# Gate logits from x transposed and attention's output, with x1 made in one VectorE instruction

## What was changed

Instead of transposing the normed x1, the logits are made in two parts that add up in PSUM: a transposed copy of x, which the host passes in (`xt`) and SyncE loads tile by tile, times a gate with its mean taken out (`gc[:, 0]`), and attention's output in the layout before it is turned back (`on`) times the same gate scaled by the attention gate (`gc[:, 1]`). The logits lack the division by the deviation, so it multiplies the difference of the two best logits instead. GpSimd adds the scaled bias to x ahead of time (`add_bias`), and VectorE makes x1 in place in one instruction. The logits of a tile are made four steps earlier (c = 4t + 7 instead of 4t + 11), those of tile 6 in the last step and those of tile 7 behind it.

```diff
+            sp.dma_start(xt[:], xtin[0]).then_inc(S["xt_in"], 16)
...
+            def load_xt(t):
+
+                sp.wait_ge(S["lgp_done"], t)
+                sp.dma_start(xt[:], xtin[t]).then_inc(S["xt_in"], 16)
...
+                if c == 12:
+                    sp.wait_ge(S["rows_clear"], 16 * E)
+                    sp.dma_start(zero[:], xtin[NT - 1]).then_inc(S["xt_last"], 16)
+                if c % 4 == 0 and c >= 12:
+                    load_xt((c - 8) // 4)
+
+            load_xt(NT - 2)
...
-            def finish_tile(t):
-
+            def add_bias(t):
+
+                pool.wait_ge(S["gbv_done"], 1)
+                pool.wait_ge(S["xn_done"], t + 1)
+                nc.gpsimd.tensor_scalar(x_sb[:, t * L:(t + 1) * L], x_sb[:, t * L:(t + 1) * L], gbv[:, 0:1], None,
+                                        ALU.add).then_inc(S["xp_done"], 1)
+
+            def inverse_root(t):
+
+                v, y, u = newton[:, 0:1], newton[:, 1:2], newton[:, 2:3]
                 pool.wait_ge(S["x2_aggr"], t + 1)
...
-                nc.gpsimd.tensor_copy(x_sb[:, t * L:(t + 1) * L], att[:])
-                nc.gpsimd.tensor_copy(mv2[:, t, :], pair2[:]).then_inc(S["x1_kept"], 1)
-
-            def inverse_root(t):
-
-                v, y, u = newton[:, 0:1], newton[:, 1:2], newton[:, 2:3]
-                pool.wait_ge(S["x1_kept"], t + 2)
...
+            add_bias(0)
+            add_bias(1)
+            for k in range(NT - 2):
+                inverse_root(k)
+                layernorm_out(k)
                 if k + 4 < NT:
                     t = k + 4
                     pool.wait_ge(S["proj_done"], 4 * t - 4)
                     pool.wait_ge(S["v_done"], t - 1)
                     nc.gpsimd.tensor_copy(cxr[:, t % 2, :], cx_sb[:, t * L:(t + 1) * L]).then_inc(S["cxr_done"], 1)
-                if k >= 2:
-                    place(k - 2)
-                    if k == 2:
+                choose(k)
+                if k >= 1:
+                    place(k - 1)
+                    if k == 1:
                         pool.wait_ge(S["rows_clear"], 16 * E)
-                    send_rows(k - 2)
-                if 1 <= k < NT - 2:
-                    choose(k - 1)
-                if k == 4:
-                    send_codes(0)
-                if k == 5:
-                    send_codes(1)
+                    send_rows(k - 1)
+                add_bias(k + 2)
+                if k >= 4:
+                    send_codes(k - 4)
...
+                t = (c - 7) // 4
+                if c % 4 == 3 and t >= 0:
                     act.wait_ge(S["lgp_done"], t + 1)
                     new = 2 if t >= 1 else 1
...
-            act.wait_ge(S["rank_done"], 1)
-            nc.scalar.copy(lgr[:, NT - 2, 1, :], ps_rank_five).then_inc(S["lgr_done"], 1)
-            act.wait_ge(S["rT_done"], 1)
-            nc.scalar.copy(xnT[:], ps_turn_six).then_inc(S["xnT_done"], 1)
             root(4, slice(NT - 1, NT))
-            act.wait_ge(S["lgp_done"], NT - 1)
-            nc.scalar.copy(lgr[:, NT - 2, 0, :], ps_lg[:, 0, :]).then_inc(S["lgr_done"], 1)
-            act.wait_ge(S["rT_done"], 2)
-            nc.scalar.copy(xnT[:], ps_turn_last).then_inc(S["xnT_done"], 1)
             weights(2)
...
+            def centre_gate():
+
+                dve.wait_ge(S["gsum_kept"], 1)
+                dve.wait_ge(S["casts_done"], 2)
+                for k in range(2):
+                    V.scalar_tensor_tensor(out=gc[:, 0, k, :], in0=lgr[:, NT, 0, :], scalar=2.0 / L, in1=gate_sb[:, k, :],
+                                           op0=ALU.mult, op1=ALU.add).then_inc(S["gatec_done"], 1)
+                dve.wait_ge(S["gatec_done"], 2)
+                V.tensor_scalar(gc[:, 1], gc[:, 0], gt[:, 0:1], None, ALU.mult).then_inc(S["gatec_done"], 1)
...
-                    if tile == 0:
-                        dve.wait_ge(S["gates_done"], 1)
-                    reach(dve, "x1_kept", 2, p, tile + 1)
-                    V.tensor_scalar(att[:], ps_t, bv_sb, gt[:, 0:1],
-                                    ALU.add, ALU.mult).then_inc(S["att_done"], 1)
-                    if tile >= 1:
-                        V.tensor_copy(xnT[:], ps_turn).then_inc(S["xnT_done"], 1)
+                    reach(dve, "xp_done", 2, p, tile + 1)
+                    x1 = x_sb[:, tile * L:(tile + 1) * L]
+                    V.scalar_tensor_tensor(out=x1, in0=ps_t, scalar=gt[:, 0:1], in1=x1, op0=ALU.mult,
+                                           op1=ALU.add).then_inc(S["x1_done"], 1)
...
-                if c % 4 == 3 and is_tile(tile):
-                    reach(dve, "att_done", 2, p, tile + 1)
-                    V.tensor_tensor(att[:], x_tile(p, tile, x_sb), att[:], ALU.add).then_inc(S["x1_done"], 1)
...
-                V.tensor_tensor(diff[:, a:end], top8[:, a:end, 1], top8[:, a:end, 0],
-                                ALU.subtract).then_inc(S["diff_done"], 1)
+                dve.wait_ge(S["xn2_done"], end)
+                link(V.tensor_tensor(diff[:, a:end], top8[:, a:end, 1], top8[:, a:end, 0], ALU.subtract))
+                V.tensor_tensor(diff[:, a:end], diff[:, a:end], rstd1[:, a:end], ALU.mult).then_inc(S["diff_done"], 1)
...
-            V.tensor_scalar(std1[:, six:t], pair2[:, 1:2], EPS, None, ALU.add).then_inc(S["xn_eps"], 1)
-            top_two(NT - 3)
-            add_picks(NT - 3)
+            V.tensor_scalar(std1[:, six:t], mv2[:, six, 1:2], EPS, None, ALU.add).then_inc(S["xn_eps"], 1)
+            top_two(six)
+            add_picks(six)
+            place(six, ps_rank_six)
...
-            dve.wait_ge(S["x1_kept"], NT)
-            dve.wait_ge(S["xn2_done"], NT - 1)
-            V.tensor_scalar(att[:], ps_t, bv_sb, gt[:, 0:1], ALU.add, ALU.mult).then_inc(S["att_done"], 1)
-            dve.wait_ge(S["att_done"], NT)
-            V.tensor_tensor(x_sb[:, t * L:], x_sb[:, t * L:], att[:], ALU.add).then_inc(S["x1_done"], 1)
+            dve.wait_ge(S["xp_done"], NT)
+            V.scalar_tensor_tensor(out=x_sb[:, t * L:], in0=ps_t, scalar=gt[:, 0:1], in1=x_sb[:, t * L:], op0=ALU.mult,
+                                   op1=ALU.add).then_inc(S["x1_done"], 1)
...
-            deviations(4, t, NT)
-            V.tensor_scalar(cx_sb[:, t * L:], x_sb[:, t * L:], mv2[:, t, 0:1], rstd1[:, t:],
-                            ALU.subtract, ALU.mult).then_inc(S["xn2_done"], 1)
-            top_two(six)
-            add_picks(six)
-            place(six, ps_rank_six)
...
             add_picks(t)
+            deviations(4, t, NT)
+            V.tensor_scalar(cx_sb[:, t * L:], x_sb[:, t * L:], mv2[:, t, 0:1], rstd1[:, t:],
+                            ALU.subtract, ALU.mult).then_inc(S["xn2_done"], 1)
+            place(t, ps_rank_last)
             differ(2)
-            place(t, ps_rank_last)
             weigh(2)
...
-            def turn_x(t, out):
-
-                pe.wait_ge(S["xn2_done"], t + 1)
+            def logits_x(t, out):
+
+                pe.wait_ge(S["gatec_done"], 3)
+                if t < NT - 1:
+                    pe.wait_ge(S["xt_in"], 16 * (t + 1))
+                else:
+                    pe.wait_ge(S["xt_last"], 16)
+                turned = xt if t < NT - 1 else zero
                 for k in range(2):
-                    ins = nc.tensor.transpose(out[:, k * P:(k + 1) * P],
-                                              cx_sb[:, t * L + k * P:t * L + (k + 1) * P], ident)
-                return ins
-
-            def logits(t, out):
-
-                pe.wait_ge(S["xnT_done"], t + 1)
+                    mm(out, lhsT=turned[:, k * P:(k + 1) * P], rhs=gc[:, 0, k, :], start=(k == 0), stop=False)
+
+            def logits_on(t, out):
+
+                pe.wait_ge(S["norm_done"], 4 * t + 4)
                 for k in range(2):
-                    ins = mm(out, lhsT=xnT[:, k * P:(k + 1) * P], rhs=gate_sb[:, k, :],
+                    ins = mm(out, lhsT=on[:, t % 2, k, :], rhs=gc[:, 1, k, :], start=False, stop=(k == 1))
+                ins.then_inc(S["lgp_done"], 1)
+
+            def sum_gate():
+
+                pe.wait_ge(S["half_set"], 1)
+                for k in range(2):
+                    ins = mm(ps_lg[:, 0, :], lhsT=newton[:, 3:4].broadcast_to([P, P]), rhs=gate_sb[:, k, :],
                              start=(k == 0), stop=(k == 1))
-                return ins
+                ins.then_inc(S["gsum_done"], 1)
...
-                    if turned >= 1:
-                        turn_x(turned - 1, ps_turn)
...
-                    logits(routed, ps_lg[:, 0, :]).then_inc(S["lgp_done"], 1)
+                    logits_x(routed, ps_lg[:, 0, :])
+                    logits_on(routed, ps_lg[:, 0, :])
...
-                        reach(pe, "att_done", 2, p, turned + 1)
-                        reach(pe, "xnT_done", 2, p, turned)
+                        reach(pe, "x1_done", 2, p, turned + 1)
...
+            ranks(NT - 2, ps_rank_six).then_inc(S["rank_done"], 1)
             values_of(NU - 1, 0, ps_o_last)
```

(98 more changed lines are left out.)

## The program it belongs to

```python
x = x + tanh(g_xattn[0]) * xattn(layernorm(x), ctx_2048, Wq, bq, Wk, bk, Wv, bv)   # x1, 8 heads over 256 positions
n = layernorm(x)                                                                  # eps 1e-5, no scale, no bias
scores = n @ gate_w.T                                                             # 8 experts
top_w, top_idx = top_k(scores, 2); top_w = softmax(top_w)
y = sum over e of combine[:, e] * ((silu(n @ w1[e].T) * (n @ w3[e].T)) @ w2[e].T)
x = x + tanh(g_ffn[0]) * y
```

## Where the time went without the edit

| | before |
|---|---|
| median of 3 runs | 357.9 us (357.45 to 358.09) |
| the profiled execution | 357.53 us, span 355.6 us |
| TensorE busy | 320.8 us (90%) |
| VectorE busy | 202.3 us (57%) |
| ScalarE busy | 144.3 us (41%) |
| GpSimd busy | 105.0 us (30%) |
| first block of expert 0 on TensorE | at 205.92 us |

### One profiled run, no edit

The page is one execution under the profiler, slowest core; times in us unless marked ns, Lnnn a source line. Parts: engine busy times, 40 slices in busy tenths (PEclk is TensorE's granted clock), DMA queues, the critical chain, the costliest instruction groups (busy, mean ns, idle before and its releaser), DMA issues. The chain is left out here.

```text
span 355.6 us, 6844 instructions
## 1 busy us (share of the span) xinstructions
PE 320.8 (90%) x2460; PEld 255.6 (72%) x2460; DVE 202.3 (57%) x573; ACT 144.3 (41%) x270; POOL 105.0 (30%) x169
## 2 busy tenths in 40 slices
PE   2558999999999999999885999999999999999970
PEld 2357887778878877886654778787878787878750
DVE  4758879888899888888747124232323232323220
ACT  2417777777767676775674010101010102020100
POOL 6010000402207052281767731322223131313140
PEclk9759999999999999999996799999999999999995
DMA  6465757655445446521128311312121212221115
GB/s 219 141 202 158 227 184 224 199 150 151 123 143 170 123 156 181 151 80 26 35 33 338 79 34 35 35 37 30 39 30 39 30 39 33 41 31 12 23 21 138
DMA packets 26008, 36.78 MB, mean 103 GB/s; under 512 B 6880, under 2 KB 21216, under 8 KB 25952
## 3 DMA queue, kind: packets, MB, share of 16 engines
q1 hardware_dynamic: 22000, 31.80, 29.9%
q0 software_dynamic: 3968, 4.48, 7.8%
HBM read 24.18 MB, written 9.00 MB: 93 GB/s over the span
## 5 line engine op out<-in xcount | busy, mean ns | idle before, releaser
L719 DVE TENSOR_REDUCE mraw<-bank 128x2 f32<-128x512 f32 x128 | 84.0, 673 | 8.0 <-PE bank L995 7.5
L995 PE MATMUL bank<-kz,qs 128*128 128x256 f32 x256 | 60.5, 332 | 9.9 <-DMA kz<-ks 6.8
L514 POOL DMA_INDIRECT acc_dram<-work_a,cg x24 | 35.7, 1488 | 103.2 <-DVE work_a L962 83.2
L582 ACT ACTIVATE work_a<-ps_st 128x1024 f32<-128x1024 f32 x64 | 63.0, 1025 | 4.3 <-PE ps_st L1004 4.3
L995 PEld LDWEIGHTS bank<-kz,qs 128*128 128x128 f32 x256 | 41.5, 197 | 19.4 <-issue 4.7
L1194 PE MATMUL ps_st<-work_a,w_sb 128*128 128x288 f32 x192 | 50.5, 406 | 0.0
L1194 PEld LDWEIGHTS ps_st<-work_a,w_sb 128*128 128x128 f32 x192 | 36.5, 190 | 10.1
L1194 PE MATMUL bank<-work_a,w_sb 128*128 128x288 f32 x160 | 42.8, 407 | 0.0
L1004 PE MATMUL ps_st<-q,kz 128*128 128x256 f32 x256 | 37.8, 290 | 0.0
L1194 PEld LDWEIGHTS bank<-work_a,w_sb 128*128 128x128 f32 x160 | 30.3, 190 | 8.3 <-DVE work_a L939 0.4
L1011 PE MATMUL ps_x<-work_a,work_b 128*32 128x256 f32 x496 | 35.9, 388 | 0.0
(11 more groups left out here) (160 smaller groups left out, 464.2 us busy)
## 6 DMA issues: line engine op xcount, KB each, us to landing
w_sb<-in_wts SPq DMA_DIRECT2D x28, 544.0 KB
kz<-ks SPq DMA_DIRECT2D x128, 32.0 KB, 2.2
xs_dram<-zero SPq DMA_DIRECT2D x8, 288.0 KB, 3.4
work_a<-xs_dram SPq DMA_DIRECT2D x8, 288.0 KB, 3.0
w_sb<-in_wts SPq DMA_DIRECT2D x1, 2176.0 KB, 11.1
acc_dram<-x_sb SPq DMA_DIRECT2D x8, 128.0 KB
x_sb<-in_xin SPq DMA_DIRECT2D x1, 896.0 KB, 7.3
cx_sb<-in_ctx SPq DMA_DIRECT2D x1, 896.0 KB, 5.8
```

Of the source, the lines that this page charges most:

```text
L514: nc.gpsimd.indirect_dma_start(out=acc_dram, out_offset=bass.IndirectOffsetOnAxis(ap=cg[0:many, m, 0:1], axis=0), in_=ys[0:many, m, :], in ...
L582: nc.scalar.activation(es[:, c % 2, 2 * pair:2 * pair + 2, :, :].rearrange("p h k q -> p (h k q)"), ps_st[:, 2 * pair:2 * pair + 2, :].rea ...
L719: V.tensor_reduce(mraw[:, v % 2, h, :], turn_bank(v, h)[:].rearrange("p (k f) -> p k f", k=2), AX, ALU.max).then_inc(S["max_done"], 1)
L995: ins = mm(turn_bank(v, h)[:, qc * L:(qc + 1) * L], lhsT=qs[:, v % 4, qc * P:(qc + 1) * P], rhs=kz[:, v % 4, h, :], start=True, stop=True)
```

## On the chip

About level: a run takes 0.41% less time than it did.

| | before | after |
|---|---|---|
| median of 17 runs each, on the same chip | 358.06 us (356.84 to 359.40) | 356.82 us (355.30 to 357.79) |
| ratio to before, 95% interval | | 0.9959 (0.9946 to 0.9972) |
| the profiled execution | 357.53 us, span 355.6 us | 357.12 us, span 355.3 us |
| mean granted TensorE clock, share of full speed | 0.954 | 0.964 |

By the ratio the change makes the kernel 0.41% faster, 1.5 us of 358 (the medians lie 1.24 us apart).

The account below looks back on a forecast made before the run. The prediction took attention (TensorE fullest, then VectorE) and the last tiles' routing chain to bind. 357.9 us less 2.5 us in the routing tail plus 0.7 us in attention made 356.1 us, between 353.4 and 358.0 us.

Parts of the forecast that it names:

- 2.5 us gained in the routing of the last tiles: Routing tail: last tile's logits 4.6 us sooner, about 3.1 us of it kept, less 0.59 us for tile 6; net 2.5 us.
- 0.7 us lost in attention: Attention: about 1.2 us more TensorE work over six tiles, 0.5 us taken back for VectorE; net 0.7 us longer.
- what VectorE keeps: Routing tail: VectorE still makes x1, variance, normed rows and choice in turn, so about 3.1 of 4.6 us is gained.
- the doubled logits of tile 6: Routing tail: tile 6's logits cost 0.59 us more, now ahead of the last exponential and the last values.
- For rows and constants alike: Ahead of the experts: the rows' places and the matmuls on constants both come 2.5 us sooner.
- whatever moves the experts' first matmul moves the end: Experts: they run back to back on TensorE, untouched, so a shift of their first matmul shifts the kernel's end.
- the second pair of logit products of a tile: Attention, TensorE: each tile gains a second pair of logit products at 0.59 us.
- the transpose that goes: Attention, TensorE: each tile loses a transpose of 0.38 us.
- VectorE's lighter work: Attention: VectorE loses a 0.42 us copy per tile and makes x1 in one pass; only 0.5 us taken back.
- The forecast way to a slower kernel: Attention: TensorE pays 0.59 us in all seven tiles, nothing back: 4.1 us against 2.5, 359.5 us; slower given chance 0.13.

## Review

### Why the prediction was right in time, and which of its steps were off

The prediction was 356.1 us, 1.8 us faster, as a sum of 2.5 us gained in the routing of the last tiles and 0.7 us lost in attention. The kernel became 1.5 us faster (ratio 0.9959, 0.9946 to 0.9972; 356.82 us). The direction and its cause were right. That the size came so close is in part luck: the routing tail gained more than forecast, attention lost less, and a loss ahead of expert 0 that was not forecast took the difference away.

**The main cause: the last tile's logits no longer stand behind its norm.** Before, x1, mean, variance, normed rows, a transpose and a copy lay between the turning of the last tile's attention output and its logits (5.22 us from the end of the one to the end of the other); after, the attention part of the logits follows the turning at once (0.35 us). With that dependence put back, together with VectorE's order that belongs to it, and all else as after the change, the rows' places (where each token's row is scattered to) came 2.04 us later (195.33 against 193.29 us), attention took as long (154.22 against 154.36 us), and the kernel took 0.9992 of the time before (0.9975 to 1.0009): the gain was gone.

**The tail gained more than forecast.** I forecast that the tail alone would bring the rows' places 2.5 us sooner, from which attention's 0.7 us was still to be taken off. They came 2.52 us sooner (193.29 against 195.81 us) although the last unit's scores started 0.56 us later, so the tail alone gave 3.08 us. The term that was too large is what VectorE keeps: about 1.5 us of what the logits gain was given up for x1, its variance, the normed rows and the choice one after another. The trace shows 0.92 us: VectorE took up the logits 0.96 instead of 0.04 us after they ended. A term too small stands against it: the last tile's output is turned 0.88 us later, counted from the last unit's scores, where 0.59 us was forecast for the doubled logits of tile 6; its ranks now stand ahead of the last unit's values too.

**"For rows and constants alike" is the step that failed.** I took the matmuls on constants, which fill TensorE until the rows have been read back, to shift by the same 2.5 us. They began 2.53 us sooner but ended 3.43 us sooner (200.51 against 203.94 us), since the clock rose earlier in them (they took 7.98 instead of 8.88 us), while the rows, read back 2.54 us sooner, took 5.00 instead of 4.48 us to land; why they took longer is not shown. So TensorE stood idle for 1.76 instead of 0.34 us, and behind that idle time the granted clock fell from 1.00 to 0.50 in the profiled execution: expert 0's first two blocks took 2.29 and 2.63 instead of 1.24 and 2.10 us, and of 2.02 us gained at the first block 0.50 us were left at the third. With it failed, in this execution, the step that whatever moves the experts' first matmul moves the end: that matmul came 2.02 us sooner, and the span became 0.3 us shorter. With 18 instead of 14 such matmuls the wait was gone, the clock stayed at 1.00, and the kernel took 355.13 us (ratio 0.9936, 0.9917 to 0.9954), 0.23% below the change itself, a difference whose intervals overlap. This fall does not come in every execution: in two more profiles of the same kernel (356.42 and 356.46 us) it came once at this place and once some 18 us earlier, and in three kernels with one thing altered it did not come behind waits of 1.46 to 1.73 us. What sets it off is open, and that the full 1.5 us is lost on average is not shown.

The Trainium skill, in "TensorE: Matmul & The Clock Gate", Part 1, "What's actually happening", says that the throttled state is the default, that activity releases it, and that the place of the release varies from run to run. The rows agree on the release: the clock is at 0.50 behind the waits of the routing tail and rises to 1.00 within the matmuls on constants, which took 7.98, 7.98 and 8.75 us in three profiles of one kernel. The fall stood in two places in these three profiles, twice behind 1.76 and 1.79 us of idle time and once behind no longer wait than in the others.

**Attention's net was near, its terms were off.** I took 0.59 us for the second pair of logit products of a tile, less 0.38 us for the transpose that goes, and gave 0.5 us back in all for VectorE's lighter work. Both sizes were busy times of pipelined instructions; in the trace the pair takes 0.44 us from its start to that of the next operation, the transpose 0.21 us. The net of 0.7 us was measured as 0.46 us (154.36 against 153.90 us from the first unit's scores to the last). With the x part of the logits made twice the kernel took 0.86%, 3.1 us, longer, the same 0.44 us in each of seven tiles. VectorE's lighter work gives more back than I took: a VectorE copy of 128x256 put back into the steps lengthened attention by 1.62 us in the trace, 0.23 us a tile. In one tile's trace the step in which the output is turned back fell from 5.55 to 5.06 us, and the step of the logits rose from 5.86 to 6.34 us; in the tiles that had both steps before, the two nearly cancel. What has nothing to cancel it is tile 0's logits, which are now made at a step that had none before (from 5.29 to 6.18 us), since every tile is routed four steps earlier, and the two products that sum the gate, which the prediction left out (0.36 us from their start to that of the next operation). Small gains in the other steps bring these two down to the 0.46 us.

**The forecast way to a slower kernel did not come.** It had TensorE pay for the added products in all seven tiles and get nothing back. TensorE does pay for all seven, 3.1 us, but the turning steps became shorter by about as much a tile.

What stays open is how often the clock falls ahead of expert 0 in the kernel before and after, and so how much of the 1.5 us is the mean of faster and slower executions.

### What to carry to other kernels

Look for a linear map that stands behind a norm: centred weights and a scale that is applied later take the norm out of the chain. The gain is what lay in that chain where nothing else ran, less what the next engine still has to do first (5.22 us lay between the turning and the logits here, 3.08 us of tail were gained), while in a full pipeline the added products cost what they take (0.44 us a tile). A filler that keeps TensorE busy until data lands is sized for one distance: after any change ahead of it, look again at the wait behind it and at the granted clock of what follows.

### What the runs showed of the hardware that I had not expected

An idle time of TensorE of 1.76 and 1.79 us was followed by a fall of the granted clock from 1.00 to 0.50 in two profiles of the changed kernel, while 1.73 us (last logits behind the norm again) was not, and neither were 1.62 and 1.46 us (x part made twice, VectorE copy put back). In one execution of the changed kernel the clock was at 0.50 at 186 to 188 us, while the last unit's values ran, where the other profiles show 1.00. The first unit's scores started between 27.89 and 28.44 us in three profiles of the same kernel.
